# Small VectorE operations of four stages go to GpSimd and ScalarE, a shift in three operations, and 1024-column exponentials in the last cross step

**Trace summary.** The page is one execution under the profiler, slowest core; times in us unless marked ns, Lnnn a source line. Parts: engine busy times, 40 slices in busy tenths (PEclk is TensorE's granted clock), DMA queues, the critical chain, the costliest instruction groups (busy, mean ns, idle before and its releaser), DMA issues.

```text
span 1025.3 us, 27065 instructions; the slowest of 8 cores (1007.3 to 1025.3 us)
## 1 busy us (share of the span) xinstructions
PE 821.6 (80%) x11064; PEld 481.2 (47%) x11064; DVE 762.6 (74%) x1217; ACT 659.8 (64%) x1260; POOL 156.3 (15%) x408
## 2 busy tenths in 40 slices
PE   6449886645777777887687789996899999999997
PEld 5228764423333333333342333564555666566664
DVE  6735133489998999999899997667577788688870
ACT  4132134312777778887564689984776888788896
POOL 3120332213332324100001000001000000000000
PEclk9569795755898999999888999998999999999999
DMA  8678115243224343320103112224032234223200
GB/s 214 104 173 222 44 28 136 66 73 74 75 68 113 84 100 85 69 68 12 37 8 87 38 36 62 64 56 112 11 89 63 68 81 88 58 55 80 51 4 7
DMA packets 73984, 75.91 MB, mean 74 GB/s; under 512 B 10233, under 2 KB 66103, under 8 KB 71736
## 3 DMA queue, kind: packets, MB, share of 16 engines
q1 hardware_dynamic: 73430, 74.09, 31.1%
q10 hardware_dynamic: 432, 0.10, 0.0%
HBM read 50.20 MB, written 23.86 MB: 72 GB/s over the span
## 4 chain that ended last, share of the span: by engine, by line
PE 45%; DVE 19%; ACT 11%; issue 6%; DMA 4%; SPq 1%; POOL 0%; ACTq 0%; DVEq 0%
PE net_psum L1100 13%; PE net_psum L1053 11%; PE net_psum L1073 9%; ACT net_probs L1279 8%; DVE net_space L1388 6%; DVE net_top_a L1384 5%; DVE net_top_b L1404 4%; PE net_psum L1081 2%; DVE net_partial L1398 2%; ACT net_space L1266 2%; DMA net_side_space<-ctx_turned 1%; PE net_psum L1175 1%; PE net_psum L1160 1%; DVE net_stat_s L1398 1%; PE net_psum L1184 1%
## 5 line engine op out<-in xcount | busy, mean ns | idle before, releaser
L1279 ACT ACTIVATE net_probs<-net_psum,net_exp_bias_plain 128x512 f32<-128x512 f32 (+1 forms) x464 | 284.3, 688 | 63.5 <-PE net_psum L1073 61.1
L1398 DVE TENSOR_REDUCE net_partial<-net_psum 128x1 f32<-128x512 f32 (+1 forms) x416 | 252.6, 662 | 58.9 <-PE net_psum L1053 58.3
L1053 PE MATMUL net_psum<-ks_cross,qs_cross 128*32 128x512 bf16 (+3 forms) x2304 | 220.7, 340 | 47.9 <-DVE net_space L1388 38.5
L1073 PE MATMUL net_psum<-qs_cross,ks_cross 128*32 128x256 bf16 (+1 forms) x3680 | 228.8, 274 | 24.6 <-ACT net_probs L1279 15.7
L1100 PE MATMUL net_psum<-net_probs,net_values_x 128*32 128x256 f32 (+1 forms) x2496 | 171.2, 389 | 13.6 <-ACT net_probs L1279 11.4
L1073 PEld LDWEIGHTS net_psum<-qs_cross,ks_cross 128*32 128x32 bf16 (+1 forms) x3680 | 126.8, 97 | 103.1 <-ACT net_probs L1279 39.3
L1279 ACT ACTIVATE net_probs<-net_psum,net_exp_bias_topk 128x512 f32<-128x512 f32 (+1 forms) x208 | 135.3, 688 | 35.4 <-PE net_psum L1081 34.8
L1266 ACT ACTIVATE net_space<-net_psum 128x512 bf16<-128x512 f32 (+1 forms) x208 | 116.8, 597 | 26.5 <-PE net_psum L1073 26.3
L1053 PEld LDWEIGHTS net_psum<-ks_cross,qs_cross 128*32 128x32 bf16 (+1 forms) x2304 | 76.4, 97 | 114.1 <-DVE net_space L1388 42.2
L1384 DVE MAX8 net_top_a<-net_psum 128x8 f32<-128x1601 f32 x64 | 116.6, 1821 | 16.8 <-PE net_psum L1053 16.5
L1404 DVE MAX8 net_top_b<-net_space 128x8 f32<-128x1601 f32 x64 | 116.9, 1826 | 1.7
(11 more groups left out here) (260 smaller groups left out, 893.9 us busy)
## 6 DMA issues: line engine op xcount, KB each, us to landing
ks_cross<-k_cross SPq DMA_DIRECT2D x72, 300.2 KB
k_cross<-net_side_space SPq DMA_DIRECT2D x30, 192.0 KB
net_values_x<-v_cross SPq DMA_DIRECT2D x12, 432.0 KB, 4.2
v_cross<-net_side_rows SPq DMA_DIRECT2D x30, 144.0 KB
qs_cross<-q_parts SPq DMA_DIRECT2D x24, 150.0 KB, 6.8
q_parts<-w_mod_sb SPq DMA_DIRECT2D x15, 192.0 KB, 2.6
q_parts<-w_first_sb SPq DMA_DIRECT2D x15, 192.0 KB, 2.4
ks_self<-k_self SPq DMA_DIRECT2D x48, 48.0 KB
```

The lines of the kernel that those rows point to most:

```text
L1053: last = pe.matmul(out[s0:s1, at:at + c1 - c0], qs[l][g][0:ROWS_ALL, h, qt * 128 + s0:qt * 128 + s1], ks[l][g][0:ROWS_ALL, h, c0:c1], star ...
L1073: last = pe.matmul(bank("st", l, n, u)[s0:s1, i * width:(i + 1) * width], ks[l][g][0:ROWS_ALL, h, c * 128 + s0:c * 128 + s1], qs[l][g][0:R ...
L1279: act.activation(probs[0:p, slot["probs", l, n, c][0], q0:q0 + BANK], bank("st", l, n, u)[0:p, :], ACT.Exp, bias=exp_bias["topk" if kind = ...
L1398: dve.tensor_reduce(out, psum[:, first_bank, 0:k * width].rearrange("p (k n) -> p k n", k=k), AX.X, ALU.max, negate=True).then_inc(s_free[ ...
```

**Old kernel.**

| what | before |
|---|---|
| time, median of 3 | 1022.96 us (1019.41 to 1026.23) |
| the profiled execution | 1027.07 us, span of its slowest core 1025.3 us |
| spans of the 8 cores | 1007.3 to 1025.3 us |
| busy: PE, DVE, ACT, POOL | 821.6, 762.6, 659.8, 156.3 us |
| 256 to 307 us: PE, DVE, ACT, POOL busy of 51 us | 37.67, 49.54, 36.90, 18.41 |
| 615 to 666 us, the same | 50.66, 35.31, 46.45, 2.45 |
| 666 to 717 us, the same | 41.06, 34.38, 31.01, 6.08 |
| 922 to 973 us, the same | 49.55, 43.14, 42.83, 1.56 |
| 973 to 1026 us, of 53 us | 44.32, 21.34, 42.18, 1.56 |

**Reference program.**

```python
# layer 1
h = ln(x) * (1 + sc_msa) + sh_msa;  x = x + g_msa * window_self_attention(h)      # stage qkv1
h = ln(x) * (1 + sc_mca) + sh_mca                                                # stage q1
scores = einsum('bqhd,bkhd->bhqk', q, k) / sqrt(8)
top_s, top_i = top_k(scores, 16)          # only the 16 largest of 1601 scores enter the softmax
x = x + g_mca * (softmax(top_s) @ gathered_v @ w_co + b_co)
x = x + g_mlp * swiglu(ln(x) * (1 + sc_mlp) + sh_mlp)                             # stage mlp1
# layer 2: plain self attention (qkv2), plain cross attention (q2), gelu mlp (mlp2)
# layer 3: x + cross_attention(ada_ln(x), ada_ln(ctx)) @ Wp + bp                  # stage q3
```

**Modification.**

`LATE_STAGES` names four pairs of batch entry and stage: q1 of entry 1, and mlp1, qkv2, q2 of entry 0. For these the addition to X ahead of the layer norm, the normalised rows, and the remainder and middle parts of the projected values are computed on GpSimd; VectorE keeps the product with the gate and the statistics. `LATE_TURNS` names three copies of the turned output that ScalarE does. The shift of a top-k step takes three operations on VectorE in place of four, gives the negative, and GpSimd multiplies by -1 before it splits the shift. The last cross step has units of 4 heads in place of 2: its scores go into a pair of banks, (0,1), (2,3) or (4,5), and one exponential takes 1024 columns. The estimated lengths in the plan are changed with it, so `arrange` can give another order everywhere.

```diff
+LATE_STAGES = ((1, 1), (0, 2), (0, 3), (0, 4))
+LATE_TURNS = (("s", 1), ("x", 0), ("s", 2))
...
+    def wide(self, n):
+
+        return self.lane == "x" and n == len(self.steps) - 1
...
+        late = (b, t) in LATE_STAGES
+        if late:
+            add("POOL", ("lateadd", b, t), 1.3, after, rank)
+            after = [(("lateadd", b, t), 0.15)]
         add("DVE", ("stats", b, t), 0.85, after, rank)
         add("POOL", ("root", b, t), 1.1, [(("stats", b, t), 0.15)], rank)
-        add("DVE", ("rows", b, t), 0.65, [(("root", b, t), 0.15)], rank)
-        add("PE", ("turnx", b, t), 0.7, [(("rows", b, t), 0.15)], rank, (one, ("turnx", b, t)))
+        rows_made = ("laterows" if late else "rows", b, t)
+        add("POOL" if late else "DVE", rows_made, 1.0 if late else 0.65, [(("root", b, t), 0.15)], rank)
+        add("PE", ("turnx", b, t), 0.7, [(rows_made, 0.15)], rank, (one, ("turnx", b, t)))
...
+        if late:
+            add("POOL", ("laterem", b, t), 2.2 if both else 1.1, [(("vals", b, t), 0.15)], rank)
+        else:
+            add("DVE", ("rem", b, t), 1.5 if both else 0.75, [(("vals", b, t), 0.15)], rank)
...
-                add("DVE", ("known", l, n), 1.0 if kind == "topk" else 0.3, known + free, soon - 0.5)
+                add("DVE", ("known", l, n), 0.8 if kind == "topk" else 0.3, known + free, soon - 0.5)
...
+                add("PE", ("st", l, n, u), 0.44 if wide else 0.22 if l == "x" else 0.4, after, rank,
+                    ("wide" if wide else "unit" if l == "x" else one, ("st", l, n, u)))
...
+        if what == "wide":
+            pairs = [[("bank", i), ("bank", i + 1)] for i in (0, 2, 4)]
...
+                def late_rows(b, t):
+                    pool.wait_ge(root_ready, nth("root", b, t))
+                    for i in range(QT):
+                        last = pool.tensor_scalar(normed[b][:, i, :], X[:, b * QT + i, :], mean_var[b][:, i, 0:1],
+                                                  inverse[b][:, i:i + 1], ALU.subtract, ALU.mult)
...
+                    for k in range(n):
+                        pool.tensor_tensor(remains[b][k], value[b][k], parts[b][k][:, 0, :], ALU.subtract).then_inc(late_part, 1)
+                    for k in range(n):
+                        pool.wait_ge(late_part, begun + k + 1)
+                        last = pool.tensor_copy(parts[b][k][:, 1, :], remains[b][k])
...
                         dve.scalar_tensor_tensor(stat[l][:, 3, :], least, -1.0, biggest, ALU.mult, ALU.max).then_inc(link, 1)
-                        dve.tensor_scalar(stat[l][:, 2, :], biggest, -1.0, EXP_SPAN, ALU.mult, ALU.add).then_inc(link, 1)
-                        dve.wait_ge(link, 3 * n + 1)
-                        dve.scalar_tensor_tensor(stat[l][:, 4, :], stat[l][:, 3, :], TIE_MARGIN, least, ALU.mult, ALU.subtract
+                        dve.wait_ge(link, 2 * n + 1)
+                        dve.scalar_tensor_tensor(stat[l][:, 4, :], stat[l][:, 3, :], -TIE_MARGIN, least, ALU.mult, ALU.add
                                                  ).then_inc(link, 1)
-                        dve.wait_ge(link, 3 * n + 3)
-                        dve.tensor_tensor(stat[l][:, n % 2, :], stat[l][:, 2, :], stat[l][:, 4, :], ALU.min).then_inc(shift_known, 1)
+                        dve.scalar_tensor_tensor(least_shift[:, n % 2, :], biggest, EXP_SPAN, stat[l][:, 4, :], ALU.subtract, ALU.max
+                                                 ).then_inc(shift_known, 1)
...
+                    width = len(slot["st", l, n, u]) * BANK
+                    act.activation(probs[0:p, slot["probs", l, n, c][0], q0:q0 + width], banks("st", l, n, u)[0:p, :], ACT.Exp,
```

More of the change, by code:

```diff
@@ L379, in units @@
             return [(c, tuple(range(HQ))) for c in range(self.chunks)]
+        if self.wide(n):
+            return [(c, tuple(range(HQ))) for c in range(self.chunks)]
         return [(c, (h, h + 1)) for c in range(self.chunks) for h in (0, 2)]
+    def wide(self, n):
+        return self.lane == "x" and n == len(self.steps) - 1
     def pairs(self):
@@ L446, in small @@
             add("PE", ("down", b, t), 3.2, ready, rank, (one, ("down", b, t)))
+            if (b, t + 1) in LATE_STAGES:
+                add("DVE", ("mlpgate", b, t), 0.6, [(("down", b, t), 0.2)], rank, None, [("down", b, t)])
+                return [(("mlpgate", b, t), 0.15)]
             add("DVE", ("mlpx", b, t), 1.1, [(("down", b, t), 0.2)], rank, None, [("down", b, t)])
@@ L530, in attend @@
                     after = after + [(("st", l, n - 1, len(lane.units(n - 1)) - 1), 0)]
-                add("PE", ("st", l, n, u), 0.22 if l == "x" else 0.4, after, rank, ("unit" if l == "x" else one, ("st", l, n, u)))
+                wide = lane.wide(n)
+                add("PE", ("st", l, n, u), 0.44 if wide else 0.22 if l == "x" else 0.4, after, rank,
+                    ("wide" if wide else "unit" if l == "x" else one, ("st", l, n, u)))
                 ready_at = [(("st", l, n, u), 0.2)]
@@ L541, in attend @@
                 first = u == 0 or units[u - 1][0] != c
-                add("ACT", ("exp", l, n, u), 0.56, ready_at, rank, ("probs", ("probs", l, n, c)) if first else None, [("st", l, n, u)])
+                add("ACT", ("exp", l, n, u), 0.98 if wide else 0.56, ready_at, rank, ("probs", ("probs", l, n, c)) if first else None, [("st", l, n, u)])
             for k, pair in enumerate(lane.pairs()):
@@ L562, in attend @@
         add("PE", ("turn", l, a), 0.7, [(("norm", l, 4 * a + 3), 0.15)], -1500, (one, ("turn", l, a)))
-        add("DVE", ("turnC", l, a), 0.45, [(("turn", l, a), 0.2)] + ([(("proj", l, a - 1), 0.1)] if a > 0 else []), -1500, None,
-            [("turn", l, a)])
+        add("ACT" if (l, a) in LATE_TURNS else "DVE", ("turnC", l, a), 0.45,
+            [(("turn", l, a), 0.2)] + ([(("proj", l, a - 1), 0.1)] if a > 0 else []), -1500, None, [("turn", l, a)])
         add("PE", ("proj", l, a), 1.5, [(("turnC", l, a), 0.15)], -1500, (one, ("proj", l, a)))
+        after_it = STAGES.index({"s": ("qkv1", "qkv2"), "x": ("q1", "q2", "q3")}[l][layer]) + 1
+        if (b, after_it) in LATE_STAGES:
+            add("DVE", ("xgate", l, a), 0.55, [(("proj", l, a), 0.2)], -1500, None, [("proj", l, a)])
+            return [(("xgate", l, a), 0.15)]
         add("DVE", ("addx", l, a), 1.0, [(("proj", l, a), 0.2)], -1500, None, [("proj", l, a)])
@@ L634, in places @@
             return None if any(p in held for p in at) else (at, max(slots[p][0] for p in at))
+        if what == "wide":
+            pairs = [[("bank", i), ("bank", i + 1)] for i in (0, 2, 4)]
+            free = [at for at in pairs if not any(p in held for p in at)]
+            if not free:
+                return None
+            best = min(free, key=lambda at: (max(slots[p][0] for p in at), at))
+            return best, max(slots[p][0] for p in best)
         at = [p for p in choices(what) if p not in held]
@@ L727, in net @@
         left = {l: sb(f"left_{l}", [128, HQ * QT]) for l in LANES}
+        least_shift = sb("least_shift", [128, 2, HQ * QT])
         partial = sb("partial", [128, 2, 4, HQ * QT])
@@ L770, in net @@
         s_ready, s_free, seconds_ready, first_ready = per_lane("s_ready"), per_lane("s_free"), sem("seconds_ready"), sem("first_ready")
-        link, shift_known = sem("link"), sem("shift_known")
+        link, shift_known, negated = sem("link"), sem("shift_known"), sem("negated")
         pool_step, parts_ready, shift_turned, shift_copied = (
@@ L779, in net @@
         x_added = per_lane("x_added")
+        late_added, late_rows_ready, late_part, late_mids_ready = (
+            sem(name) for name in ("late_added", "late_rows_ready", "late_part", "late_mids_ready"))
         v_loaded, v_rest_loaded = per_lane("v_loaded"), sem("v_rest_loaded")
@@ L784, in net @@
             sem(name) for name in ("qk_made", "vals_ready", "remain_part", "mids_ready", "split_ready", "v_projected", "v_ready"))
-        up_made, silu_ready, gelu_ready, swiglu_ready, down_made, mlp_gated, mlp_added = (
-            sem(name) for name in ("up_made", "silu_ready", "gelu_ready", "swiglu_ready", "down_made", "mlp_gated", "mlp_added"))
+        up_made, silu_ready, gelu_ready, swiglu_ready, down_made, mlp_added = (
+            sem(name) for name in ("up_made", "silu_ready", "gelu_ready", "swiglu_ready", "down_made", "mlp_added"))
+        mlp_gated = [sem(f"mlp_gated{b}") for b in range(B)]
         stored, v_stored = ([sem(f"{what}{b}") for b in range(B)] for what in ("stored", "v_stored"))
@@ L804, in wait_for @@
             kind, at = work[0], work[1]
+            if kind == "turnC":
+                eng.wait_ge(out_copied[at], work[2] + 1)
+                return
+            if kind == "xgate":
+                eng.wait_ge(gated_ready[at], QT * (work[2] + 1))
+                return
+            if kind == "mlpgate":
+                eng.wait_ge(mlp_gated[at], QT)
+                return
```

(75 more changed lines are left out.)

9 lines of the change are left out of this document (5 added, 4 removed).

**Estimate beforehand.** VectorE was taken to bound the kernel near the end of the top-k, ScalarE the last step. 1022.96 - 9.8 - 1 = 1012.2 us; with part of the gain taken off for operations hidden in waits, 1013.5 us, range 1006 to 1022.

**Effect.** Slower: a run takes 1.2% more time than it did.

The changed kernel is slower: the ratio to the kernel before is 1.0116, with a 95% interval of 1.009 to 1.0142, so some 12 us on 1023. In some executions the cores of one die run slower at a lower granted clock whatever the kernel; the ratios leave these out. The profiled execution took 1035.31 us, with a span of 1033.5 us on its slowest core.

A forecast was written before the change was run, and what follows sets the result against it.

The forecast's parts named there:

- the sum: Whole kernel: 1022.96 less 9.8 us of VectorE work near the top-k and 1 us in the last step, 1012.2 us.
- The rival that came nearest: All engines: a new order doubles VectorE's 16.5 us of waits at starts of steps, 1029 us; no chance of its own.
- The chance of 0.08: Whole kernel: chance given for slower by over 1%, beside 0.43 for faster by over 1% and 0.49 for within 1%.
- the relief: VectorE near the top-k: additions 1.7, normalised rows 2.7, remainders with casts 2.8, copies 1.3, shift operations 1.3; 9.8 us leave.
- the term for the shift in three operations: VectorE, eight top-k shifts: one operation of 0.16 us leaves each, 1.3 us in all.
- The end moves by as much: After the top-k: TensorE has the same plain cross work left, so the end comes sooner by VectorE's 9.8 us.
- VectorE bounds the stretch: Near the end of the top-k: VectorE is busy 48.72 of 52 us, TensorE 42.79, ScalarE 40.02, so VectorE bounds.
- Costs nothing: Entry 0's chain: GpSimd makes it a few microseconds longer, free because it waits for the other entry's top-k steps anyway.
- The last step: Last cross step, paced by ScalarE: 13 wide exponentials replace 26, saving about 0.1 us per start, 1 us with gaps.

**Why the forecast of a gain was wrong.**

**The main cause was not in the sum at all: the order of transfers.** The forecast was 1013.5 us, from 1022.96 less 9.8 us of VectorE work and 1 us in the last step, with 1006 to 1022 as its range; the kernel took 1.16% more than before, about 1035. The sum put the new order of the other engines at nothing. A step is the work of four heads of one batch entry; steps 0 to 7 are top-k, 8 to 23 plain, and its shift is what is subtracted per row ahead of the exponentials. The plan made with the changed lengths moved, besides others that did no such harm, two tasks on SyncE some 145 us after the last top-k shift. The key load of step 14 (three transfers of 300 KB) got ahead of the query loads of step 12, which then landed 8.4 us after their issue in place of 2.6, and the key load of step 15 ahead of the shift of step 12. TensorE stood idle 6.73 and 4.24 us for the two (at most 1.88 us at a time there before, on the slowest core), its granted clock from 717 to 768 us was 0.89 in place of 1.00, and the stretch from the shift of step 11 to that of step 13 grew from 45.9 to 61.7 us. With these two tasks alone put back the changed kernel has a ratio of 0.9968 (0.9922 to 1.0015) and the stretch takes 47.9 us; with the two alone turned round in the kernel before, the ratio is 1.0147 (1.0094 to 1.02) and the stretch 63.4 us. The plan can't see this: it lets queries land a fixed time after their issue, whatever is queued ahead of them.

That a small load waits for the large one issued just before it is what these queues show: in the old kernel, too, two query loads issued ahead of the key load landed after 2.3 and 2.6 us, and one issued behind it after 8.6. The Trainium skill, "DMA: Bandwidth & Descriptors", section "Queues, rings and completion order", says that on each DMA engine descriptors are consumed in ring order, and that SyncE owns one such row of rings; the 8.4 us against 2.6 agree.

**The rival that came nearest named the reorder, but on the wrong engine.** The forecast said that new lengths let the plan reorder every engine, and priced it as a doubling of VectorE's 16.5 us of waits at the starts of top-k steps, 1029 us. The reorder did decide the outcome, but VectorE's waits for the top-k fills did not double: on the slowest cores 16.5 us before and 15.3 after, by the median of the eight 12.7 and 15.8. That the time came near those 1029 us was luck. The chance of 0.08 for slower by over 1% was given without a look at the new order on SyncE, which the plan fixes before any run.

**The size of the relief was wrong: 9.8 us forecast, 6.1 measured (6.4 by the median of the cores).** The operations that left do have durations of 9.7 us in sum. But on VectorE the next one starts before the last has ended, so durations of single instructions don't add up: a pair of normalised rows, 336 ns each, takes 0.59 us in the timeline and not 0.67. Worst was the term for the shift in three operations, 1.3 us for eight steps: no shift became shorter by it. Kernel before, then after, the last shift on VectorE:

```profile
609.12 0.17 DVE L1414 SCALAR_TENSOR_TENSOR net_stat_x<-net_top_b,net_top_a 128x8 f32<-128x8 f32 x1
609.22 0.17 DVE L1415 TENSOR_SCALAR net_stat_x<-net_top_a 128x8 f32<-128x8 f32 x1
609.33 0.17 DVE L1417 SCALAR_TENSOR_TENSOR net_stat_x<-net_stat_x,net_top_b 128x8 f32<-128x8 f32 x1
609.54 0.17 DVE L1420 TENSOR_TENSOR net_stat_x<-net_stat_x 128x8 f32<-128x8 f32 x1
```

```profile
603.99 0.17 DVE L1509 SCALAR_TENSOR_TENSOR net_stat_x<-net_top_b,net_top_a 128x8 f32<-128x8 f32 x1
604.19 0.17 DVE L1511 SCALAR_TENSOR_TENSOR net_stat_x<-net_stat_x,net_top_b 128x8 f32<-128x8 f32 x1
604.47 0.17 DVE L1516 SCALAR_TENSOR_TENSOR net_least_shift<-net_top_a,net_stat_x 128x8 f32<-128x8 f32 x1
```

Four operations took 0.59 us from the first start to the last end, three take 0.65 (medians of the eight top-k steps on eight cores: 0.58 and 0.65): each of the three waits for the one before, and the one that left had filled such a wait.

**"The end moves by as much" failed.** The forecast let the end come sooner by all that leaves VectorE. The last top-k shift came 5.6 us sooner, but the outputs of that step 1.2 us later. Counted from the first top-k tile, VectorE was busy 6.2 us less up to that shift, but idle 3.4 us more, and the shift came 2.8 us sooner, where two runs of one program differ by as much as 2.9. That VectorE bounds the stretch was half right. Adding 8.3 us of work to it moved the last shift by 7.0 us and the time by 0.5% (0.08 to 0.93). Moving 6.0 us away to GpSimd, with every other task in its old place but the statistics, which stood one pass later, moved the last shift by 0.4 us. The time was no shorter: 1.0028 (0.9995 to 1.006), against 0.9991 (0.9964 to 1.0018) for the same kernel without these moves. VectorE's waits for TensorE between the first tile and the last shift grew by 5.9 us. So another limit lay directly below: when the fills are ready, that is TensorE's scores for the next tile, in a fixed order of scores, masks and fills on TensorE that depends on ScalarE as well. Which of the two holds the fills back wasn't isolated.

**"Costs nothing" for entry 0's longer chain is open.** The forecast said that GpSimd makes this chain longer by a few microseconds and that it costs nothing. In the changed kernel the stretch of batch entry 0 from the statistics of stage qkv2 (a self attention) to those of q2 (the cross attention behind it) took 73.3 us in place of 67.5, but with the same stages' operations on GpSimd and the old order 68.1. So it isn't the latency of GpSimd, whose normalised rows take 798 ns each where VectorE's took 336, but the new order around them. With the two tasks on SyncE put back the stretch was still 71.6 us and the kernel no slower than before (0.9968), so no cost of it shows; it wasn't measured alone.

**The last step was right in kind and too small.** The forecast gave 13 exponentials of 1024 columns in place of 26 a gain of 1 us; measured are 2.0: from the outputs of the last step but one to the last 12.8 us in place of 14.8, in all four kernels with wide exponentials. ScalarE's groups in the kernel after from 1000 us on show why, 1146 ns against two of 678:

```profile
L1368 ACT ACTIVATE net_probs<-net_psum,net_exp_bias_plain 128x1024 f32<-128x1024 f32 x12 | 12.3, 1146 | 0.0
L1368 ACT ACTIVATE net_probs<-net_psum,net_exp_bias_plain 128x512 f32<-128x512 f32 x17 | 10.2, 678 | 0.6 <-PE net_psum L1158 0.6
```

By busy time it is 12.3 / 12 = 1.03 us for 1024 columns and 10.2 / 17 = 0.60 for 512, so 0.17 us for each pair, 2.2 for 13.

**What to carry to other kernels.**

Where a planner fixes the order of all engines from estimated lengths, a change of a few lengths is a change of the whole program: compare the orders before and after on every engine, the DMA issuing one first, and look for small transfers that someone waits for behind large ones that nobody needs yet. Count an operation by the distance from start to start in a timeline and not by its duration, and don't count one that fills the wait of a dependent chain. And test a bound in both directions: an engine for which more work costs time may give nothing back for less, when the next limit is as close.

**What the runs showed of the hardware that was not expected.**

- A load of 150 KB that is issued right behind three loads of 300 KB on the same queue landed after 8.4 us, and after 8.6 in the old kernel; one issued just ahead of them after 2.3. Shifts of 6 KB behind such loads kept TensorE idle for 4.24 to 8.97 us on core 5; where it was over 8 us, the shifts had also stood ready 3.7 and 4.8 us before SyncE issued them.
- Right behind the idle time of 4.24 us TensorE's granted clock was 0.52, and 8 matmuls of 256 columns took 0.62 us in place of 0.40.
- Three dependent VectorE operations on 128x8 took 0.65 us, four with an independent one among them 0.59 (medians of 64: 0.65 and 0.58).
- GpSimd took 798 ns for a 128x128 subtraction and multiplication by per-row scalars that VectorE did in 336, but 726 ns for a 128x256 addition that VectorE did in 424:

```profile
L1042 POOL TENSOR_SCALAR w_mod_sb<-X,net_mean_var,net_inverse 128x128 f32<-128x128 f32 x6 | 4.8, 798 | 0.3
...
L1037 POOL TENSOR_TENSOR X<-X,w_mod_sb 128x256 f32<-128x256 f32 x3 | 2.2, 726 | 63.0 <-DVE w_mod_sb L1546 43.8 <-DVE w_mod_sb L1622 19.2
```
